# q, k and v of a decoder layer as three float32r products, and the layer norms applied by ScalarE

## The diff under test

The weights `wqkv` are split once into a rounded part `wqkv_hi` (ACT) and a residue `wqkv_lo` (DVE). The transposed, normalised tokens are split per batch into `xnT_hi` (ACT, the eviction from PSUM that was there before) and `xnT_lo` (DVE, new). q, k and v are hi·hi + hi·lo + lo·hi with float32r operands, 12 matmuls in place of 6 of float32, added up in the same PSUM banks. The three normalisations of a batch move from DVE to ACT, as `Identity(scale * x + bias)`; POOL computes the bias `shifted = -mean * rstd` in one more instruction for each norm.

```diff
@@ pool @@
                 pool.tensor_tensor(rstd[:, n, j:j + 1], spread[:, n, j:j + 1], const("minus_half")[0:T],
                                    ALU.pow).then_inc(rstd_ready[n], 1)
+                pool.wait_ge(rstd_ready[n], b + 1)
+                pool.sem_inc(pool_passed, 1)
+                pool.tensor_scalar(shifted[:, n, j:j + 1], mv[:, n, j, 0:1], rstd[:, n, j:j + 1], -1.0, ALU.mult, ALU.mult).then_inc(shifted_ready[n], 1)
@@ act @@
+            def normalise(n, b, r, dst):
+                act.wait_ge(shifted_ready[n], b + 1)
+                act.sem_inc(act_passed, 1)
+                act.activation(dst, xs[:, b, :], ACT.Identity, scale=rstd[:, n, r:r + 1], bias=shifted[:, n, r:r + 1]).then_inc(n_ready[n], 1)
+
             def slot(k, j):
+                if isinstance(k, int) and k == SLOT0:
+                    normalise(0, k + 2, (j + 2) % STEP, xn[:, 0, (j + 2) % STEP, :])
+                    act.wait_ge(ld_qkv, 16)
+                    for c in range(KD):
+                        act.activation(wqkv_hi[:, c, 0:2 * D], wqkv[:, c, 0:2 * D], ACT.Copy).then_inc(wqkv_hi_ready, 1)
                 if has(k + 1):
                     act.wait_ge(t1_full, k + 2)
-                    act.activation(xnT[:, p].rearrange("p k t -> p (k t)"), tp[0][:, 0:KD * T], ACT.Copy).then_inc(xnT_ready, 1)
+                    act.activation(xnT_hi[:, p].rearrange("p k t -> p (k t)"), tp[0][:, 0:KD * T], ACT.Copy).then_inc(xnT_ready, 1)
...
                     act.activation(is_end[:], tp[0][0:T, 0:T], ACT.Sign).then_inc(ends_read, 1)
+                if has(k - 2):
+                    b, r = k - 2, (j + 2) % STEP
+                    act.wait_ge(st_rows[r], 16 * (b // STEP + 1) if isinstance(b, int) else (b - r + STEP) * (16 // STEP))
+                    normalise(2, b, r, xr[:, r, 0:D])
+                if has(k - 1):
+                    normalise(1, k - 1, (j + 3) % STEP, xn[:, 1, (j + 3) % STEP, :])
                 if has(k + 1):
...
                     act.activation(x2nT[:, p].rearrange("p k t -> p (k t)"), tp[1][:, 0:KD * T], ACT.Copy).then_inc(x2nT_ready, 1)
+                if has(k + 2) and not (isinstance(k, int) and k == SLOT0):
+                    normalise(0, k + 2, (j + 2) % STEP, xn[:, 0, (j + 2) % STEP, :])
@@ pe @@
                     need(pe, rope_done, k + 1)
-                    pe.matmul(mm[0][0:T, 0:2 * D], xnT[:, p, 0, :], wqkv[:, 0, 0:2 * D], start=True, stop=False)
+                    for c in range(KD):
+                        if isinstance(k, int) and k == -1:
+                            pe.wait_ge(wqkv_hi_ready, c + 1)
+                        pe.matmul(mm[0][0:T, 0:2 * D], xnT_hi[:, p, c, :], wqkv_hi[:, c, 0:2 * D], start=(c == 0), stop=False)
+                    for c in range(KD):
+                        if isinstance(k, int) and k == -1:
+                            pe.wait_ge(wqkv_lo_ready, c + 1)
+                        pe.matmul(mm[0][0:T, 0:2 * D], xnT_hi[:, p, c, :], wqkv_lo[:, c, 0:2 * D], start=False, stop=False)
...
                     need(pe, v_ready, (k + 1) * 2)
-                    pe.matmul(mm[1][0:T, 0:D], xnT[:, p, 0, :], wqkv[:, 0, 2 * D:3 * D], start=True, stop=False)
-                    pe.matmul(mm[0][0:T, 0:2 * D], xnT[:, p, 1, :], wqkv[:, 1, 0:2 * D], start=False, stop=True).then_inc(qk_full, 1)
+                    need(pe, xnT_lo_ready, k + 2)
+                    for c in range(KD):
+                        last = pe.matmul(mm[0][0:T, 0:2 * D], xnT_lo[:, p, c, :], wqkv_hi[:, c, 0:2 * D], start=False, stop=(c == KD - 1))
+                    last.then_inc(qk_full, 1)
...
+                    for c in range(KD):
+                        pe.matmul(mm[1][0:T, 0:D], xnT_hi[:, p, c, :], wqkv_hi[:, c, 2 * D:3 * D], start=(c == 0), stop=False)
...
                     if c == 0 and has(k + 1):
-                        pe.matmul(mm[1][0:T, 0:D], xnT[:, (j + 1) % 2, 1, :], wqkv[:, 1, 2 * D:3 * D], start=False, stop=True).then_inc(v_full, 1)
...
+                        for d in range(KD):
+                            pe.matmul(mm[1][0:T, 0:D], xnT_hi[:, (j + 1) % 2, d, :], wqkv_lo[:, d, 2 * D:3 * D], start=False, stop=False)
+                        for d in range(KD):
+                            last = pe.matmul(mm[1][0:T, 0:D], xnT_lo[:, (j + 1) % 2, d, :], wqkv_hi[:, d, 2 * D:3 * D], start=False, stop=(d == KD - 1))
+                        last.then_inc(v_full, 1)
@@ dve @@
+            def token_residue(b, p):
+                dve.wait_ge(xnT_ready, b + 1)
+                dve.tensor_tensor(xnT_lo[:, p].rearrange("p k t -> p (k t)"), tp[0][:, 0:KD * T],
+                                  xnT_hi[:, p].rearrange("p k t -> p (k t)").bitcast(F32), ALU.subtract).then_inc(xnT_lo_ready, 1)
...
                                       rden[:].rearrange("t (h a) -> t h a", a=1).to_broadcast([T, H, DH]), ALU.mult).then_inc(qn_ready, 1)
+                if has(k + 1):
+                    token_residue(k + 1, (j + 1) % 2)
...
                 if has(k + 2):
                     bn_aggr(0, k + 2, r)
-                if has(k - 2):
-                    b, r = k - 2, (j + 2) % STEP
-                    dve.wait_ge(st_rows[r], 16 * (b // STEP + 1) if isinstance(b, int) else (b - r + STEP) * (16 // STEP))
-                    normalise(2, b, r, xr[:, r, 0:D])
                 if isinstance(k, int) and k == SLOT0:
                     constants_to_bf16()
-                    normalise(0, k + 2, (j + 2) % STEP, xn[:, 0, (j + 2) % STEP, :])
+                    split_wqkv()
                     carry_bytes()
...
                     dve.tensor_tensor(rot_a[:, p].rearrange("t (h d) -> t h d", d=DH), src.rearrange("t (h d) -> t h d", d=DH), cos, ALU.mult)
-                if has(k - 1):
-                    normalise(1, k - 1, (j + 3) % STEP, xn[:, 1, (j + 3) % STEP, :])
...
                     dve.tensor_tensor(turned[:, :, 1, :], halves[:, :, 0, :], sin(1), ALU.mult).then_inc(rope_done, 1)
-                if has(k + 2) and not (isinstance(k, int) and k == SLOT0):
-                    normalise(0, k + 2, (j + 2) % STEP, xn[:, 0, (j + 2) % STEP, :])
```

More of the change, by code:

```diff
@@ L169, in decoder_layer @@
         wqkv = sb("wqkv", [128, KD, 3 * D])
+        wqkv_hi = sb("wqkv_hi", [128, KD, 3 * D], F32R)
+        wqkv_lo = sb("wqkv_lo", [128, KD, 3 * D], F32R)
         wo = sb("wo", [128, KD, D])
@@ L193, in decoder_layer @@
         rstd = sb("rstd", [T, 3, STEP])
+        shifted = sb("shifted", [T, 3, STEP])
         xn = sb("xn", [T, 2, STEP, D])
-        xnT = sb("xnT", [128, 2, KD, T])
+        xnT_hi = sb("xnT_hi", [128, 2, KD, T], F32R)
+        xnT_lo = sb("xnT_lo", [128, 2, KD, T], F32R)
         rot_a = sb("rot_a", [T, 2, 2 * D])
@@ L297, in decoder_layer @@
         rstd_ready = [sem(f"rstd_ready_{i}") for i in range(3)]
+        shifted_ready = [sem(f"shifted_ready_{i}") for i in range(3)]
+        wqkv_hi_ready, wqkv_lo_ready, xnT_lo_ready = sem("wqkv_hi_ready"), sem("wqkv_lo_ready"), sem("xnT_lo_ready")
         n_ready = [sem(f"n_ready_{i}") for i in range(3)]
@@ L312, in decoder_layer @@
             sem(n) for n in ("rt_full", "logit_read", "lmax_ready", "lexp_ready", "prob_ready"))
-        dve_chain, dve_passed, pool_passed = sem("dve_chain"), sem("dve_passed"), sem("pool_passed")
+        dve_chain, dve_passed, pool_passed, act_passed = sem("dve_chain"), sem("dve_passed"), sem("pool_passed"), sem("act_passed")
         len_ready, len_summed, place_ready, consts_ready, vzero_ready, win_ready, ident_ready, tables_ready = (
@@ L490, in slot @@
                     act.wait_ge(t1_full, k + 2)
-                    act.activation(xnT[:, p].rearrange("p k t -> p (k t)"), tp[0][:, 0:KD * T], ACT.Copy).then_inc(xnT_ready, 1)
+                    act.activation(xnT_hi[:, p].rearrange("p k t -> p (k t)"), tp[0][:, 0:KD * T], ACT.Copy).then_inc(xnT_ready, 1)
+                if isinstance(k, int) and k == -1:
+                    for c in range(KD):
+                        act.activation(wqkv_hi[:, c, 2 * D:3 * D], wqkv[:, c, 2 * D:3 * D], ACT.Copy).then_inc(wqkv_hi_ready, 1)
                 if has(k - 1):
@@ L635, in slot @@
                     need(pe, n_ready[0], k + 2)
-                    need(pe, xnT_ready, k + 1)
+                    need(pe, xnT_lo_ready, k + 1)
                     need(pe, x1nT_ready, k - 1)
@@ L655, in slot @@
                     p = (j + 1) % 2
-                    if isinstance(k, int) and k == -1:
-                        pe.wait_ge(ld_qkv, 16)
                     need(pe, xnT_ready, k + 2)
@@ L670, in slot @@
                     need(pe, hit_ready, k + 1)
-                    need(pe, xnT_ready, at_most_all(k + 2))
+                    need(pe, xnT_lo_ready, at_most_all(k + 2))
                     need(pe, x1nT_ready, k - 1)
@@ L679, in slot @@
                     need(pe, v_ready, (k + 1) * 2)
-                    pe.matmul(mm[1][0:T, 0:D], xnT[:, p, 0, :], wqkv[:, 0, 2 * D:3 * D], start=True, stop=False)
```

(32 more changed lines are left out.)

## The program it belongs to

```python
x = x + attn(layernorm(x))                 # q, k, v = xn @ Wq.T, xn @ Wk.T, xn @ Wv.T; rope(q, k); elu + 1
                                           # causal linear attention, 16 heads of 16; @ Wo.T
x = x + xattn(layernorm(x), ctx, mask)     # rms norm, @ W_in.T, + b_in; depooled patches of the context added
x = x + moe(layernorm(x))                  # 8 experts of 256 x 1024, each takes its 224 highest-scored tokens

def layernorm(x):
    return (x - mean(x)) / sqrt(var(x) + 1e-5)
```

## Baseline

| | |
|---|---|
| time, median of 3 runs | 369.28 us (368.15 to 373.34) |
| the profiled execution: its own time | 369.4 us |
| its span in the profile | 367.4 us |
| busy, share of the span: PE, DVE, ACT, POOL | 81%, 76%, 50%, 44% |
| 20 us from 120 to 140 us, in the loop of slots, busy: PE, DVE, ACT, POOL | 19.33, 18.27, 10.25, 11.04 us |
| granted TensorE clock in those 20 us | 1.00 |
| from 260 us to the end (the experts), busy: PE, DVE, ACT, POOL | 97.74, 70.49, 73.16, 52.10 us of 107 |

### Profiler output for the unedited kernel

One profiled execution on the slowest core, in us unless ns is written; L12 is line 12 of the kernel. 1 busy time (PEld: TensorE's weight loads), 2 busy tenths in 40 slices (PEclk: granted clock), 3 DMA queues, 4 the chain that ended last, 5 costly groups with the idle time before them and its releaser, 6 DMA issues.

```text
span 367.4 us, 7233 instructions
## 1 busy us (share of the span) xinstructions
PE 298.3 (81%) x2283; PEld 222.3 (61%) x2283; DVE 279.7 (76%) x772; ACT 183.3 (50%) x495; POOL 160.1 (44%) x214
## 2 busy tenths in 40 slices
PE   2497999999999999999998561116599999999992
PEld 1144556666656666566565440113289999999992
DVE  2848799899998999989988726779428777887761
ACT  2114454445544445455554124571067897777950
POOL 2214574456645575456744400000523467555343
PEclk9859999999999999999999955556989999999998
DMA  7999001110111011110100000000115797777522
GB/s 238 261 297 320 4 12 54 53 21 31 51 50 50 12 38 50 50 49 1 50 25 28 25 27 14 0 1 0 29 50 183 216 264 183 239 238 202 132 25 25
DMA packets 23440, 33.09 MB, mean 90 GB/s; under 512 B 2440, under 2 KB 18572, under 8 KB 23308
## 3 DMA queue, kind: packets, MB, share of 16 engines
q1 hardware_dynamic: 20572, 29.08, 26.2%
q0 software_dynamic: 2848, 3.75, 5.8%
HBM read 27.26 MB, written 5.56 MB: 89 GB/s over the span
## 4 chain that ended last, share of the span: by engine, by line
PE 48%; DVE 24%; POOL 8%; ACT 8%; issue 8%; DMA 2%; POOLq 1%; DVEq 0%; ACTq 0%
POOL rot L435 5%; PE mm L733 4%; PE mm L822 4%; PE sc L808 4%; PE sc L810 4%; PE sc L809 4%; PE mm L824 4%; PE mm L823 4%; DVE phi L1019 3%; PE sc L741 3%; DVE hits L1062 3%; PE mm L661 3%; PE mm L746 3%; PE mm L681 3%; ACT neg L532 3%
## 5 line engine op out<-in xcount | busy, mean ns | idle before, releaser
L477 POOL DMA_INDIRECT out<-yo,idx x16 | 33.2, 2077 | 44.7 <-DVE yo L1151 42.5
L419 POOL TENSOR_SCALAR spread<-mv 112x1 f32<-112x1 f32 x48 | 13.8, 287 | 86.3 <-DVE mv L914 85.2
L461 POOL DMA_INDIRECT xg<-rows,idx x16 | 18.9, 1179 | 48.6 <-DVE idx L1122 42.8
L822 PE MATMUL mm<-w_hi,h_hi 128*112 128x256 f32 x128 | 36.5, 285 | 0.1
L1143 DVE TENSOR_TENSOR h_lo<-h_raw,h_hi 128x448 fp32r<-128x448 f32 x32 | 20.0, 625 | 21.5 <-ACT h_hi L586 21.4
L808 PE MATMUL sc<-x_hi,w_hi 128*128 128x224 f32 x128 | 35.8, 280 | 0.4 <-DVE x_lo L1130 0.4
L809 PE MATMUL sc<-x_lo,w_hi 128*128 128x224 f32 x128 | 35.9, 280 | 0.0
L810 PE MATMUL sc<-x_hi,w_lo 128*128 128x224 f32 x128 | 35.9, 280 | 0.0
L823 PE MATMUL mm<-w_lo,h_hi 128*112 128x256 f32 x128 | 35.7, 279 | 0.0
L824 PE MATMUL mm<-w_hi,h_lo 128*112 128x256 f32 x128 | 35.7, 279 | 0.0
L1014 DVE TENSOR_TENSOR sm<-sc,tab 112x448 f32<-112x448 f32 x64 | 35.5, 616 | 0.2
(11 more groups left out here) (183 smaller groups left out, 816.1 us busy)
## 6 DMA issues: line engine op xcount, KB each, us to landing
w1s<-w SPq DMA_DIRECT2D x8, 1024.0 KB, 6.9
w2s<-w SPq DMA_DIRECT2D x8, 1024.0 KB, 5.5
cx<-ctx_patches SPq DMA_DIRECT2D x16, 224.0 KB, 2.8
rows<-xr SPq DMA_DIRECT2D x16, 115.5 KB, 1.9
out<-xs SPq DMA_DIRECT2D x16, 112.0 KB, 2.4
xs<-x SPq DMA_DIRECT2D x3, 448.0 KB, 9.1
b2r<-b SPq DMA_DIRECT2D x1, 896.0 KB, 13.6
wqkv<-wqkvT SPq DMA_DIRECT2D x1, 768.0 KB, 5.5
```

Source lines behind the costliest of these rows:

```text
L477: pool.indirect_dma_start(out_rows, bass.IndirectOffsetOnAxis(ap=idx[:, h, e:e + 1], axis=0), yo[:, e % EU, h, :], None, compute_op=ALU.ad ...
L822: pe.matmul(got, h_hi[:, c, t], w2_hi[:, s, c, :], start=(c == 0), stop=False)
```

## Forecast, written ahead of the run

The prediction took each slot's chain of waits, with GpSimd last before `rot`, as the bound: +0.6 us against 0.3 of slack, about +0.3 a slot, +5 over 16; fill +1, fill and drain -1. Forecast 374.5 us, between 365 and 382.

## On the chip

Slower: a run takes 2.1% more time than it did.

The changed kernel took 376.78 us (median of 4 runs, 374.8 to 379.04) against 369.45 us before: 1.0213 times the time, 95% interval 1.0174 to 1.0251. The profiled execution took 374.8 us, its span is 372.9 us against 367.4. It was the shortest of the four, so its trace shows 5.5 us of the 7.3.

The account below looks back on a forecast made before the run.

Parts of the forecast that it names:

- within 2%: Whole kernel: the changed kernel's time stays within 2% of the kernel before; chance 0.52.
- slower by over 2%: Whole kernel: the changed kernel is slower by over 2%; chance 0.36.
- GpSimd ends last ahead of `rot`: Settled slot: bringing `rot_b` forward by 0.3 us counts for nothing, since GpSimd then ends last before `rot`.
- The price of a shift: GpSimd, one tiny operation per norm: 0.22 us and about 0.1 hand-over; two ahead of `rot`, +0.6 us.
- The residue ahead of the statistics: VectorE's residue stands ahead of norm 1's statistics, so GpSimd's run begins 0.4 us later.
- The relief of GpSimd: First `rstd` falls from 1.00 towards 0.57 us without VectorE's normalisation beside it: -0.4 us.
- the wait for `rot_b`: Ahead of `rot`: 0.3 us of slack a slot, set against GpSimd's +0.6 us.
- ScalarE has room: ScalarE: it has room for its three new passes; no time added.
- Fill and drain: Pipeline ends: splitting weights in the fill adds perhaps 1 us; lighter VectorE gives back 1 us in fill and drain.
- The relief of TensorE: Shorter products replace 0.59 us float32 ones; easing TensorE appears only in the strongest opposite case, 363 us.

## Review

### Why the prediction was right, and where its sum was off

The kernel became slower, 376.78 us against 369.45, where 374.5 with 365 to 382 was forecast. The ratio, 1.0213 (1.0174 to 1.0251), lies on the border of 2% and does not decide between "within 2%" (0.52) and "slower by over 2%" (0.36). The cause is that the work was moved from engines with the higher busy share into the chain that closes each slot. That chain runs from the scaled queries through the statistics, GpSimd's `rot`, ScalarE's `neg` and `ex`, and `phi` back to the scaled queries. Its period, the distance of two `phi`, rose from 11.68 to 12.05 us, and the drain behind the last `phi` from 29.1 to 31.8 us.

GpSimd ends last ahead of `rot`. The prediction said so, and it held. Before, `rot` waited for the rotation; after, the rotation was done at 146.31 us and `rot` started at 147.32. With nothing changed but the last shift put behind `rot` (and ScalarE's normalisation that needs it behind `ex`, which by itself left the period at 12.05), the period fell to 11.50 us, below the 11.68 of the kernel before. So GpSimd's added operations ahead of `rot` are the main cause of the longer slot, shown directly. In the whole time this move alone is not clear of noise (ratio 1.0107, interval 1.0049 to 1.0164, against 1.0139 and 1.0057 to 1.0222 without it); with all three of GpSimd's operations of norm 0 behind `rot` the ratio is 0.9982 (0.9937 to 1.0028), which is clear of the changed kernel's.

The price of a shift was the mis-sized term. It was put at 0.3 us, the operation and its hand-over. It measured 0.48 us: 0.27 for the operation and 0.21 for the wait for the `rstd` that the same engine had just made. Two of them are +0.96 us in the slot compared, and +0.90 in the mean of ten, not +0.6.

The residue ahead of the statistics was put at 0.4 us a slot; the stretch grew by 0.30 (1.51 to 1.81) in the slot compared and by 0.28 in the mean. With the residue cut to 8 columns the period fell by 0.215 us, to 11.83.

The relief of GpSimd was put at 0.4 us and measured 0.35 (`rstd` 1.00 to 0.65 us), 0.33 in the mean for `spread` and `rstd` together. The size was near, but by the traces its reason was not the one given, VectorE's normalisation beside `rstd`. What lies beside it is `hit`, a comparison of two tiles in SBUF on VectorE: every `rstd` that `hit` overlaps ends 0.40 to 0.42 us behind the end of `hit`, with or without the normalisation, and the normalisation only had `hit` come later. With the products alone changed and the normalisation left on VectorE `rstd` took 1.00 us again; with the norms alone moved it took 0.65. The Trainium skill, "SBUF — State Buffer", section "Who interferes with whom", states that a VectorE instruction with two inputs in SBUF contends with a GpSimd instruction that reads SBUF. The trace agrees, with those 0.40 to 0.42 us, though no run moves `hit` alone.

The sum of one slot is then +0.30 for the residue, +0.96 for two shifts, -0.35 for `rstd`, -0.30 for the wait for `rot_b` that `rot` no longer has, -0.10 for a shorter `rot`. That is +0.51, and +0.46 was seen in the slot compared. Over ten slots the mean was +0.37, against +0.3 forecast. That it came so near is in part luck: by the means the two shifts cost 0.3 us more than forecast and the relief was 0.07 less, while the residue cost 0.12 less, and `rot` (0.10) and the stretch from `phi` to the scaled queries (0.05) became shorter; the sum counted neither.

"ScalarE has room" was right in busy time (about 12 of 20 us) and too simple for its queue. The three passes of 0.60 us brought ScalarE to the start of `neg` at 148.65 us, level with `rot` at 148.59. With norm 0 put behind `ex` on ScalarE alone, the period stayed at 12.05 us, since `neg` then waited 0.46 us for `rot`. With GpSimd's part moved too, it fell to 11.46 us and the time to 0.9982 of the kernel before. That a cure had to reach both queues is read from the tie: GpSimd's part was not moved by itself.

Fill and drain were forecast to cancel. They did not, and this is the term of the sum that failed: the drain grew by 2.7 us. Three norms stand there one behind the other, and they took 0.67, 0.98 and 0.69 us longer. In two of them that is the shift's 0.48 and the 0.19 by which a pass of ScalarE is longer than VectorE's; in the third `spread` also fell beside a table copy of VectorE's. Another 0.37 us passed on VectorE, and no run shows why. The fill became 0.5 us shorter in spite of the split of the weights, in a run whose clock from 10 to 30 us was higher (1.00 against 0.78 and 0.70). In the two profiled executions slots, fill and drain make +6.4 us where +5 was forecast, and the last two stretches, whose code is the same, make -0.9. That execution took 374.8 us; the median is 2 us above it, and no trace shows where these lie.

The relief of TensorE was counted as nothing, and that held in the settled slots, where TensorE waits for `phi`. With the norms alone moved and the products left in float32, VectorE's `rot_a` began to wait for TensorE (5.0 us in 12 slots), but the rotation was still done 0.65 us before `rot` started. So there too the shorter products would have gained nothing as long as GpSimd ends last.

Each half alone was slower as well: the norms on ScalarE by 1.1% (interval 0.1 to 2.1%) with a period of 11.77 us, the products and their residue by 1.0% (0.6 to 1.3%) with a period of 11.89.

### What to carry to other kernels

In a pipeline written by hand, a busy share of 90% says little about what may be moved: find the chain that closes one turn and price each operation by whether it stands on it. Moving work to an idle engine adds a hand-over, and here also an operation for the bias; this one also waited for what its own engine had just made, so put such an operation behind whatever others are waiting for. Where two queues end level, moving one alone may show nothing, as with ScalarE's here; move both before dismissing either, and judge by the distance of two turns rather than by the whole time.

### What the runs showed of the hardware that was not expected

GpSimd's `TENSOR_SCALAR` on 112x1 elements costs 0.22 to 0.27 us where VectorE does not hold it up, but the one that reads the `rstd` just made waits another 0.21 us (waits of the kernel after, 40 to 180 us: us in total, times, longest):

```profile
...
POOL shifted L431 <- POOL rstd L427: 7.0, 34, 0.2
...
```

Reading a fresh result does not by itself cost that much. `rstd` reads the `spread` that the same engine has just made and starts 0.08 us behind its end (144.73 to 144.81). In the code `rstd` waits for its semaphore alone, while between the wait for `rstd` and `shifted` stands one more instruction, `sem_inc(pool_passed, 1)`, and `shifted` reads `rstd` as a scalar operand. GpSimd's first `hp`, which has both as well, waits 0.21 us for its `cxr` in the kernel before. Which of the two costs the 0.13 us, no run separates.

ScalarE's pass over 112x256 elements with a scale and a bias per partition took 606 ns, half as long again as VectorE's 405 ns. In the kernel before, the same engine evicted 128x224 elements with a scale per partition in 448 ns and without one in 358 ns (groups of 40 to 180 us: count, then busy us and mean ns, then idle before):

```profile
...
L501 ACT ACTIVATE qpad<-tp,tab 128x224 f32<-128x224 f32 x12 | 5.4, 448 | 12.0 <-PE tp L611 12.0
...
L503 ACT ACTIVATE kT<-tp 128x224 f32<-128x224 f32 x12 | 4.3, 358 | 0.0
...
```

That is 0.09 us for a scale operand. That scale and bias operands explain all of the 606 ns is argued and was not run.

The granted clock early in the run went with the products. From 10 to 20 and from 20 to 30 us it was 0.78 and 0.70 in the kernel before and 0.89 and 0.77 with the norms alone, both with float32 products. In all six profiles with float32r products it was 1.00 and then 0.97 or more. In both kinds TensorE had been busy for only about 4 to 5 of the 10 us from 10 to 20. These are single profiles, the one with the norms alone is of that kernel's longest run, and in one of the six the clock fell in the next 10 us, to 0.69; why it falls is left open.
